# The first query projection as three products of split halves, its weight in four loads, the output bias later

## The chip, the cores and the metric

The program runs on the eight cores of one Trainium2 chip. Each core has a matrix engine (TensorE, PE), three elementwise engines (VectorE, DVE; ScalarE, ACT; GpSimd, POOL), a sequencer for transfers (SyncE, SP), its own on-chip memory (SBUF) and matrix accumulator (PSUM, eight banks). Every core works on its own: cores 0 to 3 take batch 0 and cores 4 to 7 batch 1, each a quarter of 1024 query tokens, and all eight read the same weights from the chip's memory. The metric is the time on the device of the slowest core, in microseconds (us).

## What is computed

Two transformer layers on x (2 x 1024 x 512) with a context of 2 x 2048 x 512, all in fp32. Only the first attention's projection of queries, and its output bias, are touched:

```python
queries = x @ Wq.T + bq            # x is the layer-normalised input
keys    = content_embeddings @ Wk.T + bk
values  = content_embeddings @ Wv.T + bv
attn    = softmax(queries @ keys.T * C ** -0.5)
out     = (x + attn @ values) @ Wo.T + bo
x       = x_before + out           # then a low-rank FFN with gates, a 16-head attention and a gelu FFN
```

## The kernel before

A core holds 256 query tokens and two copies of the batch's token 0 for the gates: 258 columns. All of the first three blocks is one hand-written list of steps, `block_one_order` (ORDER). Every engine walks through that list and does its own part of each step; what it does is in one function per engine (`sync`, `gpsimd`, `scalar`, `vector`, `tensor` in `first_stage`). `increments` says how many instructions of a step ACT, DVE and POOL run, and from that the counts that others wait for (`ACT_AT`, `DVE_AT`, `POOL_AT`) are made. So an engine's queue is in the list's order, and an instruction that waits holds all behind it. Results of PE go to four PSUM banks in turn (the ring, `RING`), each free again when its reader is done.

The start of the list:

- `moments`, `norm`: layer norm of the three row tiles (128, 128 and 2 rows), DVE with a power on POOL. In `norm` of block 0 POOL also adds the output bias bo0 to the rows xs (L452), which are first used again by `out0`, long after.
- `rows_turn`: PE transposes the rows to columns (L822); the four column tiles are copied to xnT, two by ACT (L505), two by DVE (L691).
- `spread`: DVE makes two halves of the bias bk0, spread over a tile (L670, L672).
- `split_w` 3: the key weight w_k is split in a high and a low half, in fp32r, ACT the high (L529), DVE the low (L734).
- `query`: four outputs of 4 products each, full fp32, from w_q_v and xnT (recorded by the helper's line, L850, two records a product); ACT and DVE take high and low half of each output (L545, L677).
- `folded`: w_k applied to the query: four outputs of 12 fp32r products each, weight high and low against query high, then weight high against query low (L850); `query_bias`, 12 products (L163).
- `split` 0, 1, ...: the 1 MB pieces wk1, ctxT0 to ctxT3, ... that SP loads to four stages are split, ACT the high halves (L501), DVE three quarters of the low ones (L686), POOL the last (L468).
- `k`, `score`: the second attention's keys and the first attention's scores, on PE without a break up to the softmax.

SP's queue starts with the three tiles of x, w_q_v, w_k, and the first four pieces. ACT's queue starts with loads of small vectors, bo0 among them, spread to all 128 partitions.

## Times and profile before

| | us |
|---|---|
| median of 3 runs | 362.76 |
| lowest and highest run | 351.14, 363.89 |
| profiled execution, its own time | 354.01 |
| its slowest core's span (core 3) | 352.3 |
| spans of the eight cores | 344.8 to 352.3 |
| busy on core 3: PE, DVE, ACT, POOL | 334.4, 223.2, 150.1, 114.3 |

A span runs from a core's first to its last instruction. Busy time overlaps between the engines; only PE's comes near the span. A row of the timeline gives start, duration, engine, line, operation, output and inputs, count, and in brackets how long the engine stood before it and what released it.

### The profile page before, as it was taken

Reading aid. Unit: us, or ns where it says so; the run is one execution under the profiler, and the core shown is the slowest. Engines: PE = TensorE matmul, PEld = TensorE weight load, DVE = VectorE, ACT = ScalarE, POOL = GpSimd, SP = SyncE. Lnnn points to the kernel's source line nnn. Section 1 sums busy time; section 2 is a strip of 40 time slices with the busy share of each in tenths; the row PEclk is TensorE's granted clock in tenths of the full one; section 3 lists DMA queues with packets and bytes.
Section 4 is the critical chain, followed back from the end, with each engine's and each line's share of the span. In section 5 each row is a group of like instructions: output and inputs, shape, how many; then the busy total and the mean of one; then the engine's idle time right before and its main releaser. Section 6 shows DMA issues by size and latency. Waiting matters only on the chain.

```text
span 352.3 us, 6414 instructions; the slowest of 8 cores (344.8 to 352.3 us)
## 1 busy us (share of the span) xinstructions
PE 334.4 (95%) x2437; PEld 265.3 (75%) x2437; DVE 223.2 (63%) x383; ACT 150.1 (43%) x235; POOL 114.3 (32%) x94
## 2 busy tenths in 40 slices
PE   6699999999999399999999999999999999999896
PEld 6588889898899299677798876666666666665695
DVE  4474763678775462444657889887977885685511
ACT  0282613204852532041222125546546556883363
POOL 4411200100790024182400005566666766400400
PEclk9999999999999799999999999999999999999999
DMA  7999999673999409950275116207802990000001
GB/s 106 280 313 326 182 179 276 193 183 55 85 283 221 136 19 222 237 116 2 57 155 131 49 53 143 61 2 167 194 2 55 257 317 4 0 2 3 1 7 54
DMA packets 23166, 45.18 MB, mean 128 GB/s; under 512 B 4570, under 2 KB 7642, under 8 KB 21452
## 3 DMA queue, kind: packets, MB, share of 16 engines
q1 hardware_dynamic: 21984, 44.49, 51.4%
q10 hardware_dynamic: 1152, 0.28, 1.3%
q8 instruction: 20, 0.33, 0.4%
q14 instruction: 10, 0.08, 0.1%
HBM read 34.03 MB, written 8.93 MB: 122 GB/s over the span
## 4 chain that ended last, share of the span: by engine, by line
PE 80%; DMA 7%; DVE 6%; POOL 4%; ACT 1%; issue 1%; SPq 0%; POOLq 0%; DVEq 0%
PE ps L163 17%; PE ps L888 13%; PE ps L850 10%; PE ps L1073 9%; PE ps L1279 8%; PE ps L1267 8%; POOL o_all L477 4%; DMA stage<-in_ctx 4%; PE ps L1286 3%; DMA w_q_v<-in_wq0T 3%; DVE part_max L1207 3%; PE ps L1481 2%; PE ps L922 2%; PE ps L1475 2%; PE ps L1445 2%; DVE inverse L1182 1%
## 5 line engine op out<-in xcount | busy, mean ns | idle before, releaser
L1128 ACT ACTIVATE exps<-ps 128x1024 f32<-128x1024 f32 x64 | 62.9, 1024 | 40.6 <-PE ps L1267 40.6
L1104 POOL TENSOR_TENSOR pair_sum<-exps,exps 128x1024 f32<-128x1024 f32 x24 | 57.2, 2385 | 66.8 <-ACT exps L1128 66.8
L1207 DVE TENSOR_REDUCE part_max<-ps 128x1 f32<-128x512 f32 x96 | 61.2, 680 | 13.7 <-PE ps L1073 13.4
L1073 PE MATMUL ps<-k_aug,q_aug 100*128 100x512 f32 x128 | 48.1, 429 | 0.8 <-DVE part_max L1207 0.7
L888 PE MATMUL ps<-w_kv,ctxT 128*128 128x512 f32 x192 | 48.5, 396 | 0.0
L163 PE MATMUL ps<-ctxT,w_kv 128*128 128x512 f32 x192 | 45.0, 392 | 0.1
L888 PEld LDWEIGHTS ps<-w_kv,ctxT 128*128 128x128 f32 x192 | 35.8, 188 | 8.5 <-issue 0.5
L1267 PEld LDWEIGHTS ps<-q_aug,k_aug 100*128 100x128 f32 x256 | 36.9, 188 | 6.9 <-ACT exps L1128 2.1
L163 PEld LDWEIGHTS ps<-ctxT,w_kv 128*128 128x128 f32 x192 | 35.6, 188 | 7.6 <-issue 0.3
L1267 PE MATMUL ps<-q_aug,k_aug 100*128 100x256 f32 x256 | 40.5, 286 | 0.0
L1279 PE MATMUL ps<-exps,v_sb 128*32 128x256 f32 x512 | 34.4, 385 | 0.0
L1073 PEld LDWEIGHTS ps<-k_aug,q_aug 100*128 100x128 f32 x128 | 23.0, 188 | 14.8 <-DVE part_max L1207 10.9
L558 ACT ACTIVATE v_sb<-ps 128x512 f32<-128x512 f32 x16 | 9.6, 598 | 49.0 <-PE ps L888 48.9
L555 ACT ACTIVATE k_part<-ps,bk 128x512 fp32r<-128x512 f32 x16 | 10.9, 686 | 33.6 <-PE ps L163 25.4
L922 PE MATMUL ps<-exps_high,ctx_high 128*128 128x258 f32 x64 | 19.0, 296 | 6.0 <-DVE ctx_low L728 6.0
L707 DVE SCALAR_TENSOR_TENSOR k_part<-ps,bk,k_part 128x512 fp32r<-128x512 f32 x16 | 11.8, 740 | 20.2 <-ACT k_part L555 19.0
L163 PEld LDWEIGHTS ps<-folded,ctxT 128*128 128x128 f32 x192 | 23.4, 189 | 0.2
L163 PE MATMUL ps<-folded,ctxT 128*128 128x258 f32 x192 | 23.5, 282 | 0.0
L1279 PEld LDWEIGHTS ps<-exps,v_sb 128*32 128x32 f32 x512 | 13.5, 109 | 12.4 <-issue 5.4
L755 DVE TENSOR_REDUCE early_max<-ps 128x1 f32<-128x1024 f32 x16 | 19.5, 1224 | 5.2 <-PE ps L1073 5.2
L922 PE MATMUL ps<-exps_low,ctx_high 128*128 128x258 f32 x64 | 18.7, 293 | 0.0
L922 PE MATMUL ps<-exps_high,ctx_low 128*128 128x258 f32 x64 | 18.7, 293 | 0.0
(195 smaller groups left out, 507.2 us busy)
## 6 DMA issues: line engine op xcount, KB each, us to landing
k_aug<-scratch_k SPq DMA_DIRECT2D x48, 256.0 KB
scratch_k<-k_part SPq DMA_DIRECT2D x32, 256.0 KB, 9.2
stage<-in_ctxT SPq DMA_DIRECT2D x4, 1024.0 KB, 18.7
stage<-in_ctx SPq DMA_DIRECT2D x4, 1024.0 KB, 10.7
q_aug<-q_part SPq DMA_DIRECT2D x48, 32.0 KB, 1.9
w_q_v<-in_wq0T SPq DMA_DIRECT2D x1, 1024.0 KB, 12.1
w_k<-in_wk SPq DMA_DIRECT2D x1, 1024.0 KB, 15.3
stage<-in_wk SPq DMA_DIRECT2D x1, 1024.0 KB, 18.5
```

The costliest lines, as they stand in the source:

```text
L163: last = nc.tensor.matmul(out, w, x, start=(k == 0), stop=(k == len(pairs) - 1))
L477: nc.gpsimd.tensor_tensor(total, probsT[:, kt, :], total if kt > 1 else probsT[:, 0, :], ALU.add).then_inc(pool_done, 1)
L755: v.tensor_reduce(m.early_max[:, i // 2, i % 2:i % 2 + 1], ps[:, at:at + 2, :].rearrange("p n k -> p (n k)"), AX_X, ALU.max).then_inc(dve_ ...
L850: last = mm(out, w, x, start=(k == 0), stop=(k == len(pairs) - 1))
L888: last = mm(out, w, x, start=(j == 0), stop=(j == len(pairs) - 1))
L922: last = mm(ps[:, c, 0:NT], rows[a][:, k, cols(c)], exps[b][:, k, :], start=(n + k + i == 0), stop=(n == NCH - 1 and k == CT - 1 and i == ...
L1073: return nc.tensor.matmul(out, q_aug[u][:, h, cols(t)], k_aug[(u * HPQ + h) % HEAD_SLOTS][:, n * 512:(n + 1) * 512], start=True, stop=True)
L1104: nc.gpsimd.tensor_tensor(pair_sum[j % 2][:, :, :], probs[2 * j % P_SLOTS][:, :, :], probs[(2 * j + 1) % P_SLOTS][:, :, :], ALU.add).then_ ...
L1128: nc.scalar.activation(probs[g % P_SLOTS][:, :, :].rearrange("p (a b) q -> p a (b q)", a=2), ps[:, at:at + 2, :], ACT.Exp).then_inc(exp_do ...
L1207: v.tensor_reduce(part_max[:, h * QT + t, n:n + 1], ps[:, bank, :], AX_X, ALU.max).then_inc(first_read, 1)
L1267: last = mm(ps[:, SECOND[g % 2] + h // 2, h % 2 * OWN:(h % 2 + 1) * OWN], k_aug[(u * HPQ + h) % HEAD_SLOTS][:, cols(kt)], q_aug[u][:, h, : ...
L1279: last = mm(ps[h * HD:(h + 1) * HD, BOTH, 0:OWN], v_sb[kt // CT][:, kt % CT, (u * HPQ + h) * HD:(u * HPQ + h + 1) * HD], probs[g % P_SLOTS ...
```

## The change

The query projection becomes 48 fp32r products, high halves of weight and x first, then weight high with x low, then weight low with x high. A new step, `split_w` 4, makes the halves of the weight; all four column tiles of x get a high half from ACT and a low half from DVE, and POOL adds the two for the whole xnT, which the step `value` reads much later. The weight comes in four loads with a semaphore each. bo0 is loaded on SP behind the first four pieces, and POOL adds it in a new step `bias0` behind `split` 3. In the diff, lines of context are cut to the ones next to a change.

```diff
@@ -55,6 +56,7 @@
 EARLY = HPQ * QT * 2
+QUERY_W = 4
@@ -81,10 +83,11 @@
     return (
-        each("moments", QT + 1, 0) + each("norm", QT + 1, 0) + [("rows_turn", 0, c) for c in range(CT)] + [("spread",), ("split_w", 3)] + each("query", CT)
+        each("moments", QT + 1, 0) + each("norm", QT + 1, 0) + [("rows_turn", 0, c) for c in range(CT)]
+        + [("split_w", QUERY_W), ("spread",), ("split_w", 3)] + each("query", CT)
         + k(0, 0, 1) + [("split", 2), ("small",)] + k(0, 2, 3) + score(0)
-        + [("split", 3)] + k(1, 0, 1, 2, 3) + score(1) + [("split", 4)] + k(2, 0, 1) + score(2) + [("split_ctx", 1)] + score(3)
+        + [("split", 3)] + each("bias0", QT + 1) + k(1, 0, 1, 2, 3) + score(1) + [("split", 4)] + k(2, 0, 1) + score(2) + [("split_ctx", 1)] + score(3)
@@ -112,11 +115,15 @@
         return (CT, 0, CT) if step[1] == 2 else (CT, CT, 0)
+    if kind == "rows_turn" and step[1] == 0:
+        return 1, 1, 1
         return 1, 1, 0
+    if kind == "norm" and step[1] == 0:
+        return 0, 1, 0
         return (1, 0, 0) if step[2] % 2 == 0 else (0, 1, 0)
-    return {"moments": (0, 2, 1), "norm": (0, 1, 1), "spread": (0, 2, 0), "small": (0, 5, 0), "split": (4, 3, 1), "query": (1, 1, 0), "folded": (1, 1, 0), "query_bias": (0, 1, 0),
+    return {"moments": (0, 2, 1), "norm": (0, 1, 1), "bias0": (0, 0, 1), "spread": (0, 2, 0), "small": (0, 5, 0), "split": (4, 3, 1), "query": (1, 1, 0), "folded": (1, 1, 0), "query_bias": (0, 1, 0),
@@ -237,6 +244,8 @@
     m.w_k_parts = at("w_k_high", parts, wide, F32R), at("w_k_low", small + tile, wide, F32R)
+    m.w_q0 = at("w_q0_high", turned, wide, F32R), at("w_q0_low", small, wide, F32R)
+    m.x0_parts = [at(f"x0_part{i}", folded + i * token, [P, CT, NT], F32R) for i in range(2)]
@@ -322,7 +331,8 @@
-    raw_w, w_parts = (w_q_v, stage[SLOTS - 1], w_q_v, w_k), (m.w_v, m.w_o, m.w_q1, m.w_k_parts)
+    raw_w = w_q_v, stage[SLOTS - 1], w_q_v, w_k, w_q_v
+    w_parts = m.w_v, m.w_o, m.w_q1, m.w_k_parts, m.w_q0
@@ -359,10 +369,12 @@
             sp.dma_start(xs[0:rows, t, :], d["x"][at:at + rows, :]).then_inc(x_loaded[t], 16)
-        sp.dma_start(w_q_v[:, :, :], wide(d["wq0T"])).then_inc(wq0_loaded, 16)
+        for k in range(CT):
+            sp.dma_start(w_q_v[:, k, :], d["wq0T"][cols(k), :]).then_inc(wq0_loaded[k], 16)
             load_piece(i)
+        sp.dma_start(bo0[:, :], d["bo0"].partition_broadcast(P)).then_inc(bias0_loaded, 16)
@@ -443,13 +455,22 @@
                 g, (t, _, rows) = step[1], TILES[step[2]]
-                pool.wait_ge(dve_done, dve_before + 1)
-                if g == 0:
-                    pool.wait_ge(bias0_loaded, 16)
-                elif g == 2:
-                    pool.wait_ge(bias_loaded, 16)
-                add = (bo0[0:rows, :], xn[0:rows, t, :], bo1[0:rows, :])[g]
-                nc.gpsimd.tensor_tensor(xs[0:rows, t, :], xs[0:rows, t, :], add, ALU.add).then_inc(pool_done, 1)
+                if g > 0:
+                    pool.wait_ge(dve_done, dve_before + 1)
+                    if g == 2:
+                        pool.wait_ge(bias_loaded, 16)
+                    add = (xn[0:rows, t, :], bo1[0:rows, :])[g - 1]
+                    nc.gpsimd.tensor_tensor(xs[0:rows, t, :], xs[0:rows, t, :], add, ALU.add).then_inc(pool_done, 1)
+            elif step[0] == "bias0":
+                t, _, rows = TILES[step[1]]
+                pool.wait_ge(dve_done, DVE_AT[("norm", 0, t)])
+                pool.wait_ge(bias0_loaded, 16)
+                nc.gpsimd.tensor_tensor(xs[0:rows, t, :], xs[0:rows, t, :], bo0[0:rows, :], ALU.add).then_inc(pool_done, 1)
+            elif step[0] == "rows_turn" and increments(step)[2]:
+                c = step[2]
+                pool.wait_ge(dve_done, DVE_AT[step])
+                nc.gpsimd.tensor_tensor(xnT[:, c, :], m.x0_parts[0][:, c, :].bitcast(F32),
+                                        m.x0_parts[1][:, c, :].bitcast(F32), ALU.add).then_inc(pool_done, 1)
@@ -480,7 +501,6 @@
         act.dma_start(bk0[:, :], d["bk0"]).then_inc(query_loaded, 16)
-        act.dma_start(bo0[:, :], d["bo0"].partition_broadcast(P)).then_inc(bias0_loaded, 16)
@@ -501,7 +521,7 @@
                 _, g, c = step
-                dst, n = (xnT, NT) if g < 2 else (m.x2_parts[0], OWN)
+                dst, n = ((m.x0_parts[0], NT), (xnT, NT), (m.x2_parts[0], OWN))[g]
@@ -526,6 +547,8 @@
                 for k in range(CT):
+                    if i == QUERY_W:
+                        act.wait_ge(wq0_loaded[k], 16)
@@ -545,6 +568,8 @@
             elif kind == "folded":
+                if step[1] == 0:
+                    act.wait_ge(pool_done, POOL_AT[("rows_turn", 0, CT - 1)])
@@ -687,12 +712,13 @@
                 c = step[2]
-                if step[1] < 2:
+                if step[1] == 1:
                 else:
+                    high, low, n = (*m.x0_parts, NT) if step[1] == 0 else (*m.x2_parts, OWN)
                     dve.wait_ge(act_done, ACT_AT[step])
-                    v.tensor_tensor(m.x2_parts[1][:, c, :], ps[:, bank(step), 0:OWN], m.x2_parts[0][:, c, :].bitcast(F32),
-                                    ALU.subtract).then_inc(dve_done, 1)
+                    v.tensor_tensor(low[:, c, :], ps[:, bank(step), 0:n], high[:, c, :].bitcast(F32), ALU.subtract
+                                    ).then_inc(dve_done, 1)
@@ -756,11 +782,12 @@
                 o = step[1]
+                dve.wait_ge(pool_done, POOL_AT[("rows_turn", 0, o)])
                 t, _, rows = TILES[step[1]]
-                dve.wait_ge(pool_done, POOL_AT[("norm", 0 if kind == "out0" else 1, t)])
+                dve.wait_ge(pool_done, POOL_AT[("bias0", t) if kind == "out0" else ("norm", 1, t)])
@@ -838,6 +865,17 @@
+        def wait_x0(k, part):
+            step = ("rows_turn", 0, k)
+            pe.wait_ge(*((dve_done, DVE_AT[step]) if part else (act_done, ACT_AT[step])))
+        def wait_w_q0(k, part):
+            step = ("split_w", QUERY_W)
+            done, at = (dve_done, DVE_AT[step]) if part else (act_done, ACT_AT[step])
+            pe.wait_ge(done, at - CT + k + 1)
@@ -860,10 +898,14 @@
             elif kind == "query":
-                if step[1] == 0:
-                    pe.wait_ge(wq0_loaded, 16)
-                accumulate_as_ready(out[:, 0:NT], [(w_q_v[:, k, cols(step[1])], xnT[:, k, :]) for k in range(CT)],
-                                    lambda k: wait_turned(0, k)).then_inc(ring_done, 1)
+                pairs = [(a, b, k) for a, b in X_FIRST for k in range(CT)]
+                for i, (a, b, k) in enumerate(pairs):
+                    if step[1] == 0:
+                        wait_x0(k, b)
+                        wait_w_q0(k, a)
+                    last = mm(out[:, 0:NT], m.w_q0[a][:, k, cols(step[1])], m.x0_parts[b][:, k, :],
+                              start=(i == 0), stop=(i == len(pairs) - 1))
+                last.then_inc(ring_done, 1)
```

DVE between the layer norm and the first piece's split. The names are tiles; x_part are the halves of x, w_q_high and w_q_low those of the query weight, bias_w the spread bias. Before:

```order
L691 COPY xnT<-ps 128x258 x2
L670 CAST bias_w_83<-bk 128x512
L672 TENSOR_TENSOR bias_w_84<-bk,bias_w_83 128x512
L734 TENSOR_TENSOR w_k_low<-w_k,w_k_high 128x512 x4
L677 SCALAR_TENSOR_TENSOR q_part_82<-ps,bq,q_part_81 128x258 x4
```

Now, in the same place:

```order
L720 TENSOR_TENSOR x_part_84<-ps,x_part_83 128x258 x4
L760 TENSOR_TENSOR w_q_low<-w_q_v,w_q_high 128x512 x4
L695 CAST bias_w_87<-bk 128x512
L697 TENSOR_TENSOR bias_w_88<-bk,bias_w_87 128x512
L760 TENSOR_TENSOR w_k_low<-w_k,w_k_high 128x512 x4
L702 SCALAR_TENSOR_TENSOR q_part_86<-ps,bq,q_part_85 128x258 x4
```

Two copies became four subtractions, and four of 128x512 stand ahead of the spread bias and of the key weight's low halves.

POOL from the powers of the layer norm on. Before:

```order
L441 TENSOR_TENSOR rstd<-var,power 2x1
L452 TENSOR_TENSOR xs<-xs,bo 128x512 x2
L452 TENSOR_TENSOR xs<-xs,bo 2x512
L468 TENSOR_TENSOR w_kv_58<-stage_59,w_kv_57 128x512
L468 TENSOR_TENSOR ctxT_53<-stage_60,ctxT_49 128x512
L468 TENSOR_TENSOR ctxT_54<-stage_61,ctxT_50 128x512
L468 TENSOR_TENSOR ctxT_55<-stage_62,ctxT_51 128x512
```

Now:

```order
L453 TENSOR_TENSOR rstd<-var,power 2x1
L472 TENSOR_TENSOR xnT<-x_part_83,x_part_84 128x258 x4
L489 TENSOR_TENSOR w_kv_58<-stage_59,w_kv_57 128x512
L489 TENSOR_TENSOR ctxT_53<-stage_60,ctxT_49 128x512
L489 TENSOR_TENSOR ctxT_54<-stage_61,ctxT_50 128x512
L489 TENSOR_TENSOR ctxT_55<-stage_62,ctxT_51 128x512
L468 TENSOR_TENSOR xs<-xs,bo 128x512 x2
L468 TENSOR_TENSOR xs<-xs,bo 2x512
```

The three adds of the output bias moved behind the split of the fourth piece, and four adds for xnT stand in their place.

SP's loads at the start. Before:

```order
L361 DMA xs<-in_x 2x512
L362 DMA w_q_v<-in_wq0T 128x4x512
L363 DMA w_k<-in_wk 128x4x512
L358 DMA stage_59<-in_wk 128x4x512
L358 DMA stage_60<-in_ctxT 128x4x512
```

Now:

```order
L371 DMA xs<-in_x 2x512
L373 DMA w_q_v<-in_wq0T 128x512 x4
L374 DMA w_k<-in_wk 128x4x512
L368 DMA stage_59<-in_wk 128x4x512
L368 DMA stage_60<-in_ctxT 128x4x512
```

The one load of w_q_v is four, and all behind it is issued three places later.

## Rows read from the trace of the kernel before

**Rows 1.** The page, PE's busy tenths in 40 slices of the span.

```profile
PE   6699999999999399999999999999999999999896
```

**Rows 2.** Chain of waits of core 3: start us, us, what.

```profile
2.17 12.09 DMA w_q_v<-in_wq0T
14.35 7.21 PE ps L850 x32
21.60 6.25 PE ps L850 x48
27.86 1.45 PE ps L163 x12
29.44 53.33 PE ps L163 x324
...
105.61 12.68 DMA stage<-in_ctx
```

**Rows 3.** Busy time, granted clock and DMA in three stretches of core 3.

```profile
core 3: us, PE busy (x) PEld busy (x) DVE busy (x) ACT busy (x) POOL busy (x), PEclk, DMA share, GB/s
4.00:10.00 6.00, 6.00 (x35) 6.00 (x34) 3.98 (x12) 1.28 (x1) 1.98 (x3) 1.00 0.70 95
10.00:26.00 16.00, 12.97 (x80) 11.38 (x79) 10.31 (x17) 7.79 (x18) 5.33 (x4) 1.00 0.99 303
34.00:60.00 26.00, 26.00 (x151) 22.96 (x150) 14.20 (x27) 9.65 (x17) 2.94 (x2) 1.00 1.00 209
```

**Rows 4.** Timeline of core 3 from 0 to 35 us.

```profile
2.17 0.41 SPq L362 DMA_DIRECT2D w_q_v<-in_wq0T  x1
...
11.21 0.66 ACT L505 ACTIVATE xnT<-ps 128x258 f32<-128x258 f32 x2 [1.00 <-PE ps L822]
...
11.96 1.26 DVE L670 CAST bias_w<-bk 128x512 fp32r<-128x512 f32 x1
13.25 1.63 DVE L672 TENSOR_TENSOR bias_w<-bk,bias_w 128x512 fp32r<-128x512 f32 x1
...
17.99 2.19 ACT L529 ACTIVATE w_k_high<-w_k 128x512 fp32r<-128x512 f32 x4 [6.11 <-DMA w_k<-in_wk]
18.65 2.50 DVE L734 TENSOR_TENSOR w_k_low<-w_k,w_k_high 128x512 fp32r<-128x512 f32 x4 [3.77 <-ACT w_k_high L529]
...
21.07 1.66 DVE L677 SCALAR_TENSOR_TENSOR q_part<-ps,bq,q_part 128x258 fp32r<-128x258 f32 x4
...
22.84 1.14 PE L850 MATMUL ps<-q_part,w_k_high 128*128 128x258 f32 x8
...
25.58 2.19 ACT L501 ACTIVATE ctxT<-stage 128x512 fp32r<-128x512 f32 x4 [0.21 <-DMA stage<-in_ctxT]
...
27.85 1.44 POOL L468 TENSOR_TENSOR ctxT<-stage,ctxT 128x512 fp32r<-128x512 f32 x1 [2.16 <-ACT ctxT L501]
```

**Rows 5.** DMA of core 3: two issues with KB and us to landing; ACT's queue.

```profile
q10 hardware_dynamic: 1152, 0.28, 1.3%
...
xs<-in_x SPq DMA_DIRECT2D x2, 256.0 KB, 3.0
bo<-in_bo ACTq DMA_DIRECT2D x1, 256.0 KB, 8.6
```

**Rows 6.** Core 5, the spread bias: duration ns min/median/max, first and last start us.

```profile
L670 DVE CAST bias_w<-bk x1: 687/687/687, 11.9 to 11.9; 128x512 fp32r<-128x512 f32 x1
L672 DVE TENSOR_TENSOR bias_w<-bk,bias_w x1: 692/692/692, 12.6 to 12.6; 128x512 fp32r<-128x512 f32 x1
```

**Rows 7.** Timeline of core 3: output-bias adds, a score update, a softmax add.

```profile
10.45 3.88 POOL L452 TENSOR_TENSOR xs<-xs,bo 128x512 f32<-128x512 f32 x3 [2.65 <-DMA bo<-in_bo]
...
43.96 1.09 DVE L715 TENSOR_TENSOR o_all<-probsT,o_all 128x258 f32<-128x258 f32 x1
...
89.74 0.65 POOL L477 TENSOR_TENSOR o_all<-probsT 128x258 f32<-128x258 f32 x1 [26.86 <-ACT probsT L562]
```

**Rows 8.** Core 4, the query products: a stretch, and the timeline.

```profile
13.00:17.00 4.00, 4.00 (x12) 3.17 (x11) 1.68 (x3) 1.49 (x3) 0.30 (x1) 0.58 1.06 302
...
12.44 8.90 PE L850 MATMUL ps<-xnT,w_q_v 128*128 128x258 f32 x32 [2.10 <-DMA w_q_v<-in_wq0T]
```

More of the change, by code:

```diff
@@ L48 @@
 W_FIRST = ((0, 0), (1, 0), (0, 1))
+X_FIRST = ((0, 0), (0, 1), (1, 0))
 PIECES = ["wk1"] + [("ctxT", n) for n in range(NCH)] + ["wv1"] + [("ctx", n) for n in range(NCH)]
@@ L309, in first_stage @@
         "query_loaded", "small_loaded", "bias0_loaded", "bias_loaded", "lora_loaded")]
-    wq0_loaded, wk0_loaded, wv0_loaded, wo0_loaded, wq1_loaded = [sem(f"w{n}_loaded") for n in (
-        "q0", "k0", "v0", "o0", "q1")]
+    wk0_loaded, wv0_loaded, wo0_loaded, wq1_loaded = [sem(f"w{n}_loaded") for n in ("k0", "v0", "o0", "q1")]
+    wq0_loaded = [sem(f"wq0_loaded{k}") for k in range(CT)]
     k_stored = [sem(f"k_stored{i}") for i in range(K_SLOTS)]
@@ L519, in scalar @@
                 i = step[1]
-                act.wait_ge(w_loaded[i], 16)
+                if i != QUERY_W:
+                    act.wait_ge(w_loaded[i], 16)
                 if i == 0:
```

## The prediction

> **What bounds the kernel now.** I read the spans of the cores first (the slowest is core 3's, 352.3 us), then the strip of forty slices [rows 1]: TensorE (PE) is busy nine tenths or more in almost every slice after the first two. So only time at which PE stands still, or does avoidable work, before its long run can move the end. The chain of waits of the slowest core, 3, says where that is [rows 2]: the load of the query weight, issued at 2.17 and 12.09 us long; 7.21 us of query projection; 6.25 us of folded projection; 1.45 us of bias product; and from 29.44 the keys. Behind that PE runs without a gap (26.00 of 26.00 us busy in the stretch from 34 to 60) [rows 3]. The only later DMA on the chain is the ctx load at 105.61. It is issued behind POOL work that follows the scores, so it starts earlier by what the keys start earlier. The change's whole effect on the end is therefore, to first order, **how far the start of the keys at 29.44 moves**.
>
> The timeline of that stretch [rows 4] shows three gates, and all three must move:
> - PE itself: the last folded product and the bias product end at about 29.3.
> - The split of the first ctxT piece. ScalarE (ACT) starts it at 25.58, when its DMA has landed; POOL does the last quarter at 27.85 for 1.44 us, so until 29.29.
> - The key-side weight for the folded products. w_k lands at 17.99, ACT splits until 20.18, VectorE (DVE) until 21.15, then come the low halves of the query until 22.73.
>
> The query products end at 21.56 and the folded ones begin at 21.60: on this core PE and DVE are tied there to within half a microsecond. A faster query projection alone meets the w_k gate at once.
>
> **The query products.** Before: 16 fp32 products, recorded as 32, in 7.21 us [rows 2]. Now: 48 fp32r products. The bias product's 12 of the same width take 1.45 us, 0.121 each [rows 2]; so 48 cost 5.8 us, 1.4 less. They need not wait for the last byte:
> - x halves. ACT took 0.66 for two copies from 11.21 [rows 4]; it now does all four, to 12.6. DVE makes the low halves one behind it, four in 1.7 as the query's own four (1.66) [rows 4], to about 13.3.
> - Weight halves. ACT's four cost 2.19 and DVE's four 2.50, as for w_k [rows 4]. ACT is done with x at 12.6, so its last high half is ready no earlier than 14.8; the fourth quarter may then land as late as 14.2. DVE: 13.3 plus 2.5 is 15.8.
> - PE can do the first output's twelve as halves come, ends them at about 16.0, and the other 36 at 0.121 take 4.4: the query ends at **20.4 instead of 21.56, 1.2 earlier**.
>
> **The load.** Four issues in place of one put three more on SP (0.41 us each [rows 4], 1.2 in all) ahead of w_k. Bytes already queued cover that: the engines are full from 10 on (DMA share 0.99, 303 GB/s [rows 3]). The moved bias load takes 256 KB off the head of the line. At 303 GB/s that is 0.26 MB, **0.85 us** that w_k and ctxT may land earlier; none if its 8.6 us to landing [rows 5] lay in time that the weight loads couldn't use. Its new place is behind the four stage loads, needed by POOL after 44.8, so I charge nothing; if that cover fails only the first output rows, past 140, would wait.
>
> **DVE decides.** Ahead of the w_k low halves DVE had two xnT copies, a cast (1.26) and a subtract (1.63) of the spread bias [rows 4]. It now has four x low halves (1.7), four weight low halves (2.5) and the spread pair. On core 5 that pair took 0.69 and 0.69 [rows 6], so core 3's cost 1.5 us more beside the POOL adds of the output bias, which leave this place. New POOL work comes: four adds of 128x258 for the whole xnT, 0.65 each alone [rows 7], beside DVE's weight low halves. Rows of before bound the collision. Nothing at the low end. At the high end each add holds DVE up once, 4 x 0.65 = 2.6; the subtract of the spread pair was longer by 0.94 on core 3 than on core 5, more than a whole such add [rows 4, 6]. From 11.6: 1.7 + 2.5 + 1.4 = 5.6, so 17.2 alone and 19.8 at worst; I take the middle, 18.5, since both kinds of row occur here. Against 18.65 before, when w_k's first high half was ready, that is equal. So w_k's low halves end at 21.0 (20.3 if w_k lands 0.85 earlier and nothing collides, 22.3 at worst), and the query's low halves 1.66 later, at 22.7; the first folded output needs the last of them for its twelfth product and ends at 22.9. It ended at about 23.3: its last four begin at 22.84 [rows 4], at 0.12 each. The Trainium skill (SBUF — State Buffer, the section on practical consequences) says that a DVE instruction with two SBUF inputs and a GpSimd instruction that reads SBUF exclude each other, which would put the sum at the high end, 19.8 rather than 18.5.
>
> **The sum at the keys.** PE is free at 20.4, the weight at 21.0: folded products start 0.6 earlier than 21.60 and their first output ends 0.4 earlier, the start between 1.2 earlier (20.4) and 0.7 later (22.3). 36 of the 48 and the bias product follow back to back. POOL's last quarter of ctxT moves with ACT's split, which stands behind the second folded copy and the landing of ctxT; both move by about half to 0.85 us. **The keys start 0.5 us earlier.** The lower bound of the effect is 1.2 earlier, the upper 0.7 later. The output-bias adds, three in 3.88 us [rows 7], now run on POOL at 44.8 to 48.7 beside score updates on DVE. The longest of those took 1.09 us already [rows 7]; if each of the three adds holds one up by its whole length, that is 3.9 us, where PE has four banks in its ring and DVE is busy 14.20 of 26.00 us [rows 3]: free. What PE does after the query products is unchanged.
>
> The profiled execution's own time is 354.0 us, its slowest span 352.3 and 1.7 around it. 354.0 - 0.5 = **353.5 us**. The three runs shown were 351.1, 362.8 and 363.9: the profiled one lies near the lower end, 2.4% under their median. About 2% is what a measurement of this kernel can tell from no change, four times the largest effect computed here.
>
> **Rivals.**
> - *Fully hidden, or the split is not worth it.* w_k and ctxT land when they did, DVE is not earlier: 0, so 354.0. For it: on cores 5 and 3 folded products wait for DVE's query halves, not for PE; against it: the bytes taken off. Chance 0.25.
> - *Faster: the early queue opens.* From 4 to 10 us the DMA engines moved only 95 GB/s at 0.70 share [rows 3], while ACT's queue worked through 1152 packets [rows 5], 128 of them the bias. If one row read 128 times by each core is what slows all, up to 6 x (303 - 95)/303 = 4.1 us come back on landings; DVE's chain (17.2 + 2.5 = 19.7) and PE's 20.4 then decide, so at most 1.2 at the folded products and about 1.5 at the keys: 352.5. Against: a thousand packets of small vectors stay. Chance 0.15.
> - *Slower: the clock falls inside the query.* Core 4's PE stood 2.10 us before its query products and ran them in 8.90, mean clock 0.58 from 13 to 17 [rows 8], near the lower of the two levels (1.2 against 2.4 GHz); core 3 stood still until 14.35 and kept 1.00 [rows 2, 3]. Now PE comes out of the transposes into twelve products with gaps between. A fall there costs 8.90 - 7.21 = 1.7 on an end at 20.4: 22.1. It decides only beyond 1.2 (the margin to 21.60); then, with DVE at its worst 22.3, the keys start 0.7 later: 354.7. Chance 0.18.
> - *Slower: each quarter pays its own way.* A 256 KB tile took 3.0 us from issue to landing [rows 5], of which 0.85 is bytes: 2.15 that three more quarters would add if they don't overlap, 6.5 us in all. The fourth quarter lands at 20, PE and DVE end 5 us later: 359. Against: the second x tile made nobody wait though it was issued only 0.4 behind the first. The Trainium skill (DMA: Bandwidth & Descriptors, Measured) asks for transfers of 1 MiB or more to reach three quarters of the peak, which speaks against quarters of 256 KB. Chance 0.02.
>
> **How the numbers follow.** The forecast, half a microsecond off the profiled time, has 0.40; its own band is 352.8 to 354.7. The rivals have the rest. None reaches 7 us, 2% of the time, so *within 2%* would have everything but for what the traces can't exclude: landings on eight cores share memory, and the ctx load at 105.61 took 12.68 us [rows 2], so a shift that changes who collides there may give or take some microseconds. I leave 0.03 for faster, 0.04 for slower, 0.93 for the same. The range has to hold the median of a few runs, which here lay from 351.1 to 363.9 by themselves: the lower end is 351.1 less 1.5 = 349.6, the upper 363.9 + 0.7 = 364.6.
>
> **What would show it.** The query products should end near 20.4 on the slowest core, PE starting them before 14; four POOL adds of 0.65 to 1.3 us beside weight low halves of 0.68 or more; folded products starting at about 21.1, waiting for DVE or ACT, not for PE; ctxT's first piece landing before 25.58; keys at about 28.9. If folded products wait for PE, the query was mis-sized; if w_k lands later than 17.99, the extra issues or the quarters cost something; if the keys start over 2 us earlier, the early queue was the cause. Wrong altogether would be a changed gap at the ctx load, or PE slices below nine tenths between 30 and 83.

## The result and the profile after

The changed kernel is slower, by 1.0%: 1.0096 times the kernel before, 95% interval 1.0071 to 1.0121, from 20 runs of each. That is 3.4 us of 354. The forecast was 0.5 us the other way. The medians of all runs are 355.77 us (after) and 354.61 us (before); the second contains seven runs near 364 us, a time that in later runs of this kernel went with a lower granted clock on some cores, and the ratio leaves those out.

The strip of the profiled execution (355.49 us, slowest span 353.8 us on core 0), PE's busy tenths and the granted clock, and the line of ACT's queue, beside [rows 1] and [rows 5]:

```profile
PE   6699999999999499999999999999999999999896
PEclk9879999999999879999999999999999999999999
q10 hardware_dynamic: 1008, 0.02, 0.2%
```

The picture is the one of before: PE is the bound, and in the first two thirds only the two slices at the start and the one at the ctx load stand out. Three stretches of core 0 beside [rows 3] (columns as there: busy us of PE, PEld, DVE, ACT, POOL, then clock, DMA share, GB/s):

```profile
4.00:10.00 6.00, 6.00 (x38) 6.00 (x37) 4.19 (x12) 1.49 (x2) 1.98 (x3) 1.00 0.88 243
10.00:26.00 16.00, 12.95 (x75) 11.47 (x73) 11.79 (x20) 9.09 (x20) 3.72 (x4) 0.79 1.00 303
34.00:60.00 26.00, 26.00 (x143) 22.64 (x142) 16.48 (x26) 8.93 (x15) 7.24 (x5) 1.00 0.92 196
```

From 4 to 10 us the engines of this core now moved 243 GB/s. The 95 of [rows 3] were the slowest core's and the lowest of the eight; over all cores the mean went from 171 (95 to 208) to 201 (164 to 243). From 34 to 60 PE is as full as before, with the three output-bias adds now in it. From 10 to 26 PE's clock is 0.79 where it was 1.00. The chain of waits of core 0 beside [rows 2]:

```profile
12.78 3.36 DVE w_q_low L760 x3
16.88 6.91 PE ps L906 x37
24.34 5.72 PE ps L888 x45
30.07 54.61 PE ps L170 x336
107.48 11.39 DMA stage<-in_ctx
122.20 8.43 PE ps L964 x48
```

No load is on it at the start any more. The query's own low weight halves and its products are: the query ends at 23.8, not 20.4, and the keys start at 31.36. The timeline of the same stretch, beside [rows 4]; first ACT, then POOL, DVE and PE:

```profile
10.86 1.22 ACT L525 ACTIVATE x_part<-ps 128x258 fp32r<-128x258 f32 x4 [5.23 <-PE ps L849]
11.94 2.21 ACT L552 ACTIVATE w_q_high<-w_q_v 128x512 fp32r<-128x512 f32 x4
14.24 2.19 ACT L552 ACTIVATE w_k_high<-w_k 128x512 fp32r<-128x512 f32 x4
...
11.86 3.72 POOL L472 TENSOR_TENSOR xnT<-x_part,x_part 128x258 f32<-128x258 f32 x4 [3.85 <-DVE x_part L720]
...
11.35 1.43 DVE L720 TENSOR_TENSOR x_part<-ps,x_part 128x258 fp32r<-128x258 f32 x4 [2.77 <-ACT x_part L525]
12.70 4.04 DVE L760 TENSOR_TENSOR w_q_low<-w_q_v,w_q_high 128x512 fp32r<-128x512 f32 x4
...
17.71 2.49 DVE L760 TENSOR_TENSOR w_k_low<-w_k,w_k_high 128x512 fp32r<-128x512 f32 x4
...
12.73 0.36 PE L906 MATMUL ps<-x_part,w_q_high 128*128 128x258 f32 x1 [1.72 <-ACT w_q_high L552]
13.25 0.36 PE L906 MATMUL ps<-x_part,w_q_high 128*128 128x258 f32 x1 [0.16 <-ACT w_q_high L552]
...
16.27 1.16 PE L906 MATMUL ps<-x_part,w_q_low 128*128 128x258 f32 x2 [0.59 <-DVE w_q_low L760]
17.23 1.92 PE L906 MATMUL ps<-x_part,w_q_high 128*128 128x258 f32 x8
...
22.17 1.12 PE L906 MATMUL ps<-x_part,w_q_high 128*128 128x258 f32 x8
```

Three things are to be seen. w_k is there at 14.24 where ACT of core 3 waited for it until 17.99 (over the cores 14.2 to 16.0, before 15.2 to 19.0): the loads are earlier by more than 0.85 us. DVE's four low halves of the query weight take 4.04 us beside POOL's four adds, where the same operation on w_k takes 2.49. And eight products of one shape take 1.92 us from 17.23 but 1.12 from 22.17. The granted clock in short stretches of core 0 says why:

```profile
14.00:15.00 1.00, 0.84 (x6) 0.74 (x6) 1.00 (x2) 0.91 (x3) 1.00 (x2) 1.00 1.01 326
15.00:16.00 1.00, 0.68 (x4) 0.39 (x2) 1.00 (x1) 1.00 (x3) 0.58 (x1) 0.53 1.02 379
16.00:21.00 5.00, 4.67 (x20) 4.44 (x21) 4.94 (x10) 1.39 (x3) 0.00 (x0) 0.50 1.04 351
21.00:22.00 1.00, 1.00 (x7) 1.00 (x6) 0.11 (x1) 0.00 (x0) 0.00 (x0) 0.56 1.03 320
```

PE stood 1.72 us, then ran first products with gaps between, and from 15 to about 22 its clock is at the lower of the two levels (1.2 GHz). All eight cores show this, with the query ending at 22.4 to 23.8 and the keys starting at 30.0 to 31.4 (mean 30.9; before 28.6 to 32.7, mean 29.4). Only cores 1, 2, 4 and 6 of the kernel before had a fall inside the query.

### The profile page after: what moved, and what is told of

It is laid out like the page before. It is cut to its first block, busy times and chain, and to the rows that moved or that the text cites. A ratio compares the mean times of both kernels' runs of the same rounds, so it can differ in the third digit from the quotient of the medians.

```text
span 353.8 us, 6482 instructions; the slowest of 8 cores (347.1 to 353.8 us)
## 1 busy us (share of the span) xinstructions
PE 337.4 (95%) x2453; PEld 268.6 (76%) x2453; DVE 228.6 (65%) x389; ACT 153.1 (43%) x241; POOL 118.4 (33%) x98
## 4 chain that ended last, share of the span: by engine, by line
PE 82%; DVE 7%; POOL 5%; DMA 3%; ACT 1%; issue 1%; POOLq 0%; DVEq 0%; SPq 0%
PE ps L170 17%; PE ps L930 13%; PE ps L1115 9%; PE ps L1321 8%; PE ps L1309 8%; PE ps L888 7%; POOL o_all L498 4%; PE ps L1328 3%; DMA stage<-in_ctx 3%; DVE part_max L1249 3%; PE ps L964 2%; PE ps L1523 2%; PE ps L906 2%; PE ps L1517 2%; PE ps L1487 2%; PE ps L816 2%
## 5 line engine op out<-in xcount | busy, mean ns | idle before, releaser
L1115 PEld LDWEIGHTS ps<-k_aug,q_aug 100*128 100x128 f32 x128 | 23.0, 188 | 14.8 <-DVE part_max L1249 10.9
```

What stands on the lines that cost most here:

```text
L1115: return nc.tensor.matmul(out, q_aug[u][:, h, cols(t)], k_aug[(u * HPQ + h) % HEAD_SLOTS][:, n * 512:(n + 1) * 512], start=True, stop=True)
```

## The experiments

The theory after the comparison: the moved bias load gives time, the query products take more than that, through their chain of halves, a DVE/POOL collision and the clock; and the wait at the ctx load is not constant. The rivals: the products cost nothing but the collision; the loads in quarters cost something; the shift at the keys explains the end alone. Keys' start is the mean over the eight cores of the profiled run, with the earliest and latest; the mean span is over all cores and all compared runs. The kernel before has a mean span of 345.6 beside the experiments of this table; beside the changed kernel its runs below 356 us had a median of 353.0 us, against 350.2 to 350.8 here, so between chips one to three us have to be allowed for where times or spans from different chips are set side by side.

| kernel | ratio to before (95%) | median us | keys start, us | mean span, us |
|---|---|---|---|---|
| changed kernel | 1.0096 (1.0071 to 1.0121) | 355.8 | 30.9 (30.0 to 31.4) | 351.5 |
| bias_only | 0.9939 (0.9908 to 0.9969) | 348.5 | 26.3 (25.4 to 27.5) | 343.8 |
| split_only | 1.0135 (1.0104 to 1.0166) | 355.6 | 31.8 (30.8 to 34.8) | 350.6 |
| warm | 1.0069 (1.0037 to 1.0102) | 353.2 | 28.8 (28.4 to 29.1) | 348.3 |
| late | 1.0053 (1.0025 to 1.0081) | 352.4 | 29.2 (28.7 to 29.6) | 347.6 |
| warm_late | 1.0064 (1.0033 to 1.0096) | 352.8 | 28.0 (27.6 to 28.8) | 347.5 |
| load_early | 0.9957 (0.9919 to 0.9994) | 349.8 | 28.1 (26.6 to 30.9) | 345.2 |
| pad | 1.0031 (0.9991 to 1.0072) | 351.4 | 29.4 (29.0 to 29.9) | 346.9 |
| four_loads | 0.9917 (0.9882 to 0.9953) | 348.3 | 25.9 (25.6 to 26.2) | 344.1 |

### The two halves of the change apart

bias_only is the kernel before with the output bias loaded behind the four pieces and added in the step `bias0`; its edit is that part of the diff above, whose core is

```diff
-        act.dma_start(bo0[:, :], d["bo0"].partition_broadcast(P)).then_inc(bias0_loaded, 16)
+        sp.dma_start(bo0[:, :], d["bo0"].partition_broadcast(P)).then_inc(bias0_loaded, 16)
```

> The kernel before with one part of the change: the output bias is loaded behind the stage pieces and added by POOL behind the fourth split; the query projection stays fp32 with one weight load. If the slowdown comes from the split products and the clock they run at, this is not slower than before: ratio 0.996 to 1.000, the query weight and w_k land 1 to 4 us earlier, keys start at 28 to 29. If the moved bias work (its later load, or three POOL adds beside the score updates) costs the time, the ratio is 1.005 to 1.010 and PE shows gaps between 40 and 60 us.

split_only is the changed kernel with exactly that line, the adds in `norm` and the counts put back.

> The changed kernel with the output bias loaded and added as before; so the split products and the four loads alone. If the split products carry the loss, the ratio is 1.008 to 1.013 (the loads are later again and the three POOL adds stand beside the halves on DVE), the granted clock falls to the lower level inside the query products on all cores, keys start at 31 or later. If the moved bias is the cause, the ratio is 0.998 to 1.002.

The bias alone makes the kernel 0.6% faster, more than was expected, and the rest of the change alone makes it 1.35% slower. In bias_only the fp32 query products run from 11.10 on core 0 and w_k lands at 14.2; the clock is 1.00 on all cores up to 30 us. In split_only POOL's adds of the output bias end on seven cores as DVE's low halves begin, and the four low halves take 4.4 to 5.2 us beside the adds for xnT. On core 3 both sets of adds meet them, DVE:

```profile
12.97 6.77 DVE L759 TENSOR_TENSOR w_q_low<-w_q_v,w_q_high 128x512 fp32r<-128x512 f32 x4
```

6.77 us for what takes 2.49 alone; one of the four subtractions took 3.81 us by itself.

### Which part of the moved bias counts: the load or the adds

load_early is bias_only with that one line of the load back on ACT's queue; the adds stay late.

> The kernel with the moved bias alone, but its load back on ACT's queue at the start; only POOL's three adds stay late. If the load of one row to 128 partitions holds up the early queue, the query weight lands at 12.4 to 14.3 again, w_k at 15 to 18, and keys start at 28 to 29.5: ratio 0.998 to 1.001. If POOL's adds beside DVE's spread bias held up the start, keys start at 25.5 to 27.5 and the ratio stays at 0.994.

The keys' mean goes from 26.3 to 28.1. Core 0 shows the largest difference. The view of its DMA from 0 to 30 us in 40 slices, GB/s, bias_only first and then load_early:

```profile
GB/s 0 0 71 253 324 209 242 260 279 213 168 173 228 311 280 378 301 336 320 358 393 391 319 289 303 360 339 333 344 358 341 289 172 167 153 147 295 344 330 355
```

```profile
GB/s 0 0 93 286 267 171 79 22 60 90 154 162 256 280 345 324 311 354 299 260 307 369 330 344 287 344 347 311 328 320 339 330 284 330 363 320 303 232 145 156
```

From the seventh slice (4.5 us) to the tenth the rate on this core is 22 to 90 GB/s with the bias load in ACT's queue, 213 to 279 without it. The query starts at 14.46 instead of 11.10, PE having stood 3.15 us before it, and takes 8.89. Other cores differ less, and some not at all. From 4.5 to 7.5 us the rate over the eight cores is 182 GB/s in the mean (97 to 249) in bias_only, 134 (63 to 202) in load_early and 119 (55 to 160) in the kernel before. The query starts at 11.4 in the mean (10.6 to 12.7) in bias_only and at 12.7 (11.8 to 14.5) in load_early, where on cores 0 and 5 the clock fell inside it as well.

So the load, one 2 KB row read 128 times, is 1.8 us of what the moved bias gives at the keys. For the later adds 0.2 to 1.3 us are left, as three profiles of the kernel before, two of them of versions that differ only at the ctx load (wo_late_before, short_before, below), have their keys at 28.3, 28.5 and 29.4; that is no more than these differ among themselves. In the ratio the two kernels' intervals overlap, so for the time the load's part is not shown.

### The clock and the collision

warm puts 13 idle products (128x128) between the early products, late makes POOL's xnT adds wait for DVE's last low half of the query weight, warm_late does both:

```diff
+                        for _ in range(5 if i == 0 else 1 if b == 0 else 0):
+                            mm(ps[:, 0, 0:P], ones[:, :], ident[:, :], start=True, stop=True)
                         wait_x0(k, b)
```

```diff
-                pool.wait_ge(dve_done, DVE_AT[step])
+                pool.wait_ge(dve_done, DVE_AT[("split_w", QUERY_W)])
```

> The changed kernel with 13 products of ones and identity more on TensorE, whose results nobody reads: five between the transposes and the first query product, one ahead of each of the other high-by-high and low-weight products of the first output. If the clock falls because PE has only single products with gaps there, it stays at the upper level until the folded products, the query ends at 20 to 21 instead of 22.4 to 23.8, keys start 2 to 2.5 earlier than in the changed kernel (28.3 to 29), ratio to before 0.996 to 1.003. If DVE's and POOL's collision sets the time, PE still waits for the last low half of the weight until 16.3, and the ratio stays at 1.007 to 1.011.

> The changed kernel, but POOL's four adds for the whole xnT wait until DVE has made all low halves of the query weight. If the collision on those halves is the cause, they take 2.5 instead of 4.0 us, end at 15.2, PE's first output ends 1 earlier, and with fewer gaps the clock falls for a shorter stretch: ratio 1.000 to 1.005. If the clock falls anyway because PE comes out of 1.7 us of rest into single products half a microsecond apart, the query runs at the lower level as long as before and the gain is at most 0.5 us: ratio 1.007 to 1.010.

> The changed kernel with both edits: the 13 idle products of ones that keep TensorE at work, and POOL's adds behind the low halves of the query weight. If the halves' way (x halves, weight halves, then 36 products at 0.12) is what the split costs and the clock what is lost besides, the query ends at 20.0 to 20.5, keys start at 27.5 to 28.3, still 1.5 to 2.5 later than in the kernel with the moved bias alone (25.4 to 27.5); ratio to before 0.997 to 1.003. If only clock and collision cost anything, keys start at 26 to 27 and the ratio equals the moved bias's 0.994.

In warm the clock from 13 to 22 is 1.00 (0.62 in the changed kernel), DVE's four low halves still take 4.04 us, and the keys start 2.1 us earlier: that is what the clock gives back while the collision stands. From warm to warm_late the four take 2.49 and the keys start another 0.8 us earlier: the collision's part once the clock is kept. Core 0, first of warm, then of warm_late:

```profile
13.00:22.00 9.00, 8.54 (x66) 7.90 (x65) 8.16 (x15) 5.15 (x11) 1.84 (x2) 1.00 1.02 344
...
11.95 4.04 DVE L760 TENSOR_TENSOR w_q_low<-w_q_v,w_q_high 128x512 fp32r<-128x512 f32 x4
```

```profile
11.91 2.49 DVE L760 TENSOR_TENSOR w_q_low<-w_q_v,w_q_high 128x512 fp32r<-128x512 f32 x4
...
15.80 4.14 DVE L760 TENSOR_TENSOR w_k_low<-w_k,w_k_high 128x512 fp32r<-128x512 f32 x4
14.48 4.32 POOL L472 TENSOR_TENSOR xnT<-x_part,x_part 128x258 f32<-128x258 f32 x4 [6.19 <-DVE w_q_low L760]
```

The collision has moved on to w_k's low halves, where it costs less. late alone gives 1.7 us at the keys: with the low halves in time PE's gaps are shorter, and on cores 1 and 6 the clock never falls, on the others less (0.94 in the mean from 0 to 30, where the changed kernel has 0.89). So the two causes are linked, and their parts depend on which is mended first: 2.1 and 0.8 this way round, 1.7 and 1.2 the other. The two together are 2.9 us either way. The times follow less than the keys: warm was expected at 0.996 to 1.003 and took 1.0069, warm_late at 0.997 to 1.003 and took 1.0064. The Trainium skill (TensorE: Matmul & The Clock Gate, Part 1) says that the chip sets PE's clock by how busy PE has been recently; warm agrees, as nothing but idle products was added.

Even with both mended the keys start at 28.0, 1.7 us behind bias_only. Most of that rest is the chain itself. On core 0 of bias_only the fp32 products start at 11.1 and end 7.2 us later at 18.3. On core 0 of warm_late DVE's last low half is there at 14.4, and 36 products of 0.121 stand behind the first output, so the query cannot end before about 18.8. It ended at 20.1, as the first output ended only at 15.6: the idle products between the early ones take PE's time too, so up to 1.2 us of it may be their own.

### The quarters, and a pad

four_loads is bias_only with the fp32 weight loaded in the change's four transfers, PE waiting for each in turn.

> The kernel with the moved bias and the fp32 query projection, but the weight in four loads, each product of the first output waiting for its own quarter. If the quarters help when nothing has to be split, the query starts at once behind the transposes' copies (10.9 to 11.2 on every core instead of 10.6 to 12.7) and keys start up to 1 us earlier: ratio 0.991 to 0.994. If every quarter costs fixed time, w_k lands 1 us or more later and the ratio is 0.996 to 0.999.

It cannot be told from bias_only: its ratio is lower (the intervals overlap), its mean span is 344.1 against 343.8, on another chip. Its cores lie close together: the query starts at 10.8 to 11.5 on all. Three more issues and loads of 256 KB cost nothing that these runs show.

pad is bias_only with 14 idle products ahead of the keys, to see what a later start of the keys is worth.

> The kernel with the moved bias alone, with 14 products of ones (about 3.3 us at the upper clock) between the bias product and the first key product; no result uses them. If the start of the keys moves the end one for one, the ratio is 0.994 + 3.3/351 = 1.003. If the later ctx load and its contention absorb a delay, it stays below 0.998; if a later start makes the ctx load collide more, it is over 1.007.

The keys start 3.1 us later in the mean and the kernel takes 0.92% (3.2 us) more: in this pair, from two chips, the shift went to the end one for one. But pad's keys start 1.4 us later than warm_late's, and yet warm_late is not faster (1.0031 against 1.0064, mean spans 346.9 and 347.5). The intervals overlap, but if the keys were all, warm_late should be 1.4 us faster. Something behind the keys seems to cost the split versions more.

### The wait at the ctx load

The views of PE's waits from 97 to 135 us, first of core 3 of the kernel before, then of core 0 of the changed one:

```profile
PE ps L922 <- DVE ctx_low L728: 6.0, 1, 6.0
```

```profile
PE ps L964 <- DVE ctx_low L754: 4.7, 1, 4.7
```

Between cores this wait runs from 0 to 6.0 us in the kernel before and from 1.0 to 4.8 in the changed one, and the rest of the span follows it: span less keys' start is 315.2 us on a core of the kernel before that did not wait and 322.9 on the one that waited 6.0. In the mean of the eight cores of these two profiles the wait is 3.3 us before and 3.6 now. In the short kernels only a quarter of the last ctx piece is loaded, so that their output is wrong in what depends on the rest:

```diff
-            sp.dma_start(stage[slot][:, :, :], src).then_inc(stage_loaded[slot], 16)
+            if what == ("ctx", NCH - 1):
+                sp.dma_start(stage[slot][:, 0, :], src[:, 0, :]).then_inc(stage_loaded[slot], 16)
```

> The kernel before, but the last ctx piece, whose load is the only later transfer on the chain, brings a quarter of its 1 MB (the other three quarters keep old data, so the output differs). Ledger theory: the load no longer makes PE wait anywhere, every core's span is its keys' start plus 315, so with keys at 29 (one core up to 32.7) the slowest span is 344.5 to 347.5 and the ratio 0.985 to 0.99. Rival, the wait at 105 is not for this transfer's bytes but for the queue it stands in: spans stay above 320 behind the keys and the ratio is 1.00.

> The changed kernel with the same quarter of the last ctx piece. Ledger theory: keys at 31.3, spans 346.5, so it lies behind the short kernel before by the keys' 2 us (0.5 to 0.6%) and no more; whatever it lost beyond that at the full load was wait. Rival, the split products cost something behind the keys too: the distance stays at 1.0% and span minus keys is over 316.

> Only the bias moved, and the same quarter of the last ctx piece. Ledger theory: keys at 26 to 27.5, slowest span 341 to 342.5, ratio 0.972 to 0.978, so 1.2 to 1.4% under the short changed kernel (keys 5 us apart). Rival, the early keys are given back at the ctx load even so: under 0.8%.

> The changed kernel with idle products between the early ones and POOL's adds moved back, and the same quarter of the last ctx piece. With the full load its keys started 1 us earlier than the kernel before's, yet it took 0.6% longer. Ledger theory: that was the ctx wait alone, so here it comes out 0.2 to 0.4% faster than the short kernel before and 0.7 to 0.9% faster than the short changed one. Rival, the split version is slower behind the keys: it comes out no faster than the short kernel before, with span minus keys over 316.

| kernel with the short load | runs compared | median us | under the full load, us | keys, mean us | mean span | under the full load, us |
|---|---|---|---|---|---|---|
| short_before | 2 | 347.5 | 5.5 | 28.5 | 343.6 | 2.5 |
| short_after | 4 | 348.5 | 7.2 | 30.9 | 345.8 | 5.7 |
| short_bias | 1 | 344.8 | 3.4 | 26.4 | 341.4 | 2.4 |
| short_warm_late | 4 | 345.9 | 6.9 | 28.2 | 343.2 | 4.3 |

(Full and short kernel before ran on one chip, the other pairs on two, with the allowance named above.) On all 32 profiled cores PE no longer waits there, and span less keys' start is 314.8 to 315.9. So nothing else behind the keys makes a difference between the kernels: not the adds moved to POOL, not the products. Without the wait the changed kernel is behind by 2.2 us a core, about its keys' 2.4, and by 1.0 in its time. The full load then takes 7.2 us of its time and 5.5 of the kernel before's: 1.0 and 1.7 are most of the 3.4. The 1.7 is a difference of medians, three of them from four runs or fewer. It joins two chips, on which the kernel before had the same median, 353.0. In spans the loss is 5.7 us a core against 2.5, but the two kept profiles do not show it: there the span less keys' start is 320.6 in the mean against 319.9. So why the kernel before loses less, and how much, stays open.

warm_late is the better pair. At the full load it was 0.64% behind the kernel before though its keys start earlier. At the short load the two are level or warm_late ahead: mean span 343.2 against 343.6, median 345.9 against 347.5, keys at 28.2 against 28.5. As far as these six short runs show, what it lost was at that load. (short_before has two runs and short_bias one, so they have no ratio. short_after was 0.9839, 0.9782 to 0.9896, and short_warm_late 0.9772, 0.9714 to 0.9831, of the full kernel before on their chip.)

The time lost is more than the wait. Core 3 of the changed kernel, which waited 4.6 us, and then of short_after:

```profile
120.00:135.00 15.00, 13.99 (x86) 13.50 (x87) 9.28 (x16) 6.61 (x14) 3.15 (x5) 0.79 0.26 63
```

```profile
120.00:135.00 15.00, 15.00 (x103) 13.92 (x102) 6.59 (x12) 4.29 (x12) 5.82 (x8) 1.00 0.62 140
```

Behind the stand PE's clock falls, to 0.79 in this stretch; 322.2 less 315.0 is 7.2 us for 4.6 us of standing.

What makes the load late? The output weight's load (1 MB) is issued 3.7 us behind it on the same queue. The last kernels hold it until the ctx piece has landed:

```diff
                 sp.wait_ge(attend_done, 2)
+                sp.wait_ge(stage_loaded[(len(PIECES) - 1) % SLOTS], 16 * (1 + (len(PIECES) - 1) // SLOTS))
```

> The kernel before with the output weight's load (1 MB, issued 3.7 us behind the last ctx piece) held until that piece has landed. If the two share the engines, the ctx piece lands 1 to 4 us earlier where it was late (12.7 us to the split becomes 9 or less), PE waits under 2 us on every core, ratio 0.985 to 0.995. Rival, other cores' ctx loads or the stores of the keys ahead of it are what it competes with: nothing moves, ratio 0.998 to 1.003.

> The changed kernel with the same hold. If sharing with the output weight's load is why it waits more, PE's wait of 1.0 to 4.8 us there falls to under 2 us on every core and the ratio to the kernel before from 1.0096 to about 0.99 to 1.00. Rival: unchanged, 1.007 to 1.012, diff from issue to split still 9 to 11.5 us.

> Bias moved, the fp32 query weight in four loads, and the same hold. If sharing decides, PE's wait of 0.5 to 4.1 us goes and the ratio falls from 0.9917 to 0.980 to 0.987. Rival: stays 0.990 to 0.993.

The changed kernel gained less than expected (about 0.99 to 1.00): 1.0061 (1.0034 to 1.0089), mean span 348.8 instead of 351.5 on another chip. In its profile PE waits 0 to 1.5 us there instead of 1.0 to 4.8, but that execution was the fastest of the ten, 350.9 us against a median of 353.7, so the others waited longer or began their keys later. Core 3, ACT's split of that piece, first of the changed kernel, then of wo_late_after:

```profile
117.70 2.19 ACT L536 ACTIVATE ctx_high<-stage 128x512 fp32r<-128x512 f32 x4 [6.42 <-DMA stage<-in_ctx]
```

```profile
112.83 2.20 ACT L537 ACTIVATE ctx_high<-stage 128x512 fp32r<-128x512 f32 x4 [2.17 <-DMA stage<-in_ctx]
```

From the issue to the split that is 11.3 us (from 106.41) and 7.0 (from 105.88). The kernel before hardly gained: 0.9972 (0.9935 to 1.0009), mean spans 345.6 and 345.8, waits still up to 3.5. So sharing the engines with the output weight's load is a part of what the changed kernel lost there: 1.2 us by the two ratios (1.0061 against 1.0096, whose intervals still touch), 2.7 of 5.7 us a core by the mean spans. The other cores' ctx loads and the stores of the keys ahead of it were not tested. Why that load hurts the changed kernel and not the kernel before, though it is issued 3.7 us behind the other in both, these runs don't say. Cores closer in step might collide more, but pad and four_loads have theirs within 1 us too and lose about 2.5 and 3.2 us a core (mean span less keys' start, less 315). That stays open. On four_loads the hold could not be judged: the first timing left one run to compare (349.25 us), and in the second the changed version and most cores of the kernel before ran at a granted clock near 0.91 (363.1 against 364.6 us, 0.9956, 0.9933 to 0.9979).

> Bias moved, fp32 query weight in four loads, the output weight's load held until the last ctx piece has landed. In a profile with only one undisturbed die its six undisturbed cores waited 0 to 1.9 us there. If sharing with that load is what makes PE wait in this version too: 0.982 to 0.988. Rival, as in the kernel before the hold moves nothing measurable: 0.989 to 0.993.

## Why the prediction was wrong

The step that failed first is the term of the query products: "the other 36 at 0.121 take 4.4: the query ends at 20.4". They took 6.4 us, most of them at half the clock, behind low halves that came 0.9 us late, and the query ended at 22.4 to 23.8. With it fell the step that DVE and not PE decides. The second failed step is the ctx load's wait, taken as fixed.

- **What bounds the kernel: right.** The strip is the same, PE is full from 34 to 60, and the effect up to the keys is the shift at the keys. The output-bias adds on POOL are free there, as said (PE is 26.00 of 26.00 us busy beside them).
- **"The query ends at 20.4": failed, it ends at 22.4 to 23.8.** Three terms of the sum. The loads and ACT's halves were earlier than said (high halves done at 14.2, not 14.8). DVE's low halves ended at 16.7, not 15.8: this line of the sum took them at 2.5, uncollided, while the DVE line further down charged half a collision; the measured 4.04 is 1.5 of the 2.6 that were the high end. The Trainium skill's rule on the shared port (SBUF — State Buffer, practical consequences), by which the two exclude each other, put the sum at the high end of 2.6. The trace agrees that each holds the other up (POOL's four adds took 0.93 each instead of 0.65), but the size, 1.5, lay nearer to the middle of 1.3 that the DVE line took. That the whole DVE line came out at 17.7 and not 18.5 has other reasons: it began at 11.35 and not 11.6, the x halves took 1.35 and not 1.7, and the spread pair about 1.0 and not 1.4. Then the 36 at 0.121: they ran at 0.24 for most of their length, and took on core 0 from 17.4 to 23.8, 2.0 us more than 4.4.
- **The rival of the clock: right in its mechanism, mis-sized and under-rated.** It had 0.18, from one core in eight whose rows were shown. The trace had four such cores among the eight, and the split products turn it into all eight. Its price, 1.7, was near the measured 2.1, but it was weighed against a margin of 1.2 to a gate at w_k that had gone.
- **"0.85 us that w_k and ctxT may land earlier": failed.** w_k's split began at 14.2 to 16.0, where it had been 15.2 to 19.0, and ctxT's first piece made nobody wait. The rival of the early queue (0.15) had the mechanism, though it took its 95 GB/s from the slowest core alone, where the mean of the eight was 171. It said that DVE's chain and PE's 20.4 then decide and give at most 1.5 at the keys: the right place and the wrong sign, since PE's 20.4 was the failed number.
- **"DVE decides": failed.** w_k's low halves ended at 20.2 on core 0, before the query did. The folded products waited for PE, which the prediction named as the sign of a mis-sized query.
- **"The keys start 0.5 us earlier": they start 1.5 to 2.4 us later** (profiles of the full and of the short kernels). From bias_only the ledger is 26.3, plus 1.7 for the chain of halves with the idle products, 0.8 for the collision, 2.1 for the clock: 30.9. Before stands at 28.3 to 29.4, so the moved bias gave 2 to 3.
- **Quarters and issues: right.** They cost nothing (four_loads). The Trainium skill's advice of transfers of 1 MiB or more (DMA: Bandwidth & Descriptors, Measured) did not show in this place: the weight in quarters of 256 KB ran at 0.9917, in one load at 0.9939.
- **The ctx load "starts earlier by what the keys start earlier", its wait taken as fixed: failed.** It was called the sign of being wrong altogether, and given "some microseconds" at a chance of a few per cent. By the medians it is more than half of what could be laid to a cause, 1.7 us of the time against 1.0 from the start of the keys, with the doubts said above. The profiled run of before was itself above its kind there: 354.0 us with a slowest core that had waited 6.0, against medians of 350.2 to 353.0 in the comparisons. The base of the sum was that run, so the 353.5 stood 1 to 4 us high for a kernel forecast as equal, and that the median fell only 2.3 us from it hides a part of the miss.

## What to carry to other kernels

Splitting an fp32 product in three makes its PE time shorter (48 products of 0.121, 5.8 us, against 7.2 us here) and its start later: compare the two from the landing of the weight to the last product, with the elementwise engines' halves and the PE clock in the sum. Check every core's granted clock in the stretch that is changed; a few sparse products behind a stand can put the following dozens at half speed. Where one late transfer ends the chain, take the spread of its wait over all cores as the uncertainty of the sum, not the one core's number.

## What the runs showed of the hardware

- A load that reads one 2 KB row for all 128 partitions, in the queue with the small vectors, delayed the weight loads on another queue: the query started at 12.7 instead of 11.4 us in the mean of the cores, the keys at 28.1 instead of 26.3. The DMA rate from 4.5 to 7.5 us was 134 GB/s with it and 182 without, 63 and 249 on the core that differed most.
- DVE's subtraction of two 128x512 tiles (0.68 us) beside POOL's adds of two tiles: four took 4.04 beside four 128x258 adds (which took 0.93 each instead of 0.65), 4.4 to 5.2 on seven cores of split_only, and 6.77 on the one where adds of 128x512 ran beside them too, one of the four being 3.81 us long.
- PE's clock stayed at its lower level (0.50) from 16 to 21 us though it was busy 4.67 of these 5.00 us; idle products of 128x128 in the gaps kept it at 1.00.
- A stand of PE at the ctx load costs more than it lasts: 4.6 us of standing, 7.2 us of span.
